# Smaller packs of biases and depthwise weights in a convolution and attention block on eight cores

### Which function is being tuned?

```python
# x: (4, 32, 48, 48)
x = gelu(ln2d(conv1x1(inp, p1_w, p1_b), n1_g, n1_b))
x_cnn, attn_in = jnp.split(x, 2, axis=1)                 # 16 channels each
x_cnn = gelu(dwconv3x3(x_cnn, dw_w, dw_b))
pooled = x_cnn.mean(axis=(2, 3), keepdims=True)
ch_ia = jax.nn.sigmoid(conv1x1(gelu(conv1x1(pooled, ci_w1, ci_b1)), ci_w2, ci_b2))
# inside attention_cc(attn_in, ch_ia, ...):
qkv = dwconv3x3(conv1x1(x, qkv_w, qkv_b), qdw_w, qdw_b)  # zero padding AFTER qkv_b is added
q, k, v = jnp.split(qkv, 3, axis=1)
# channel attention over pairs of channels, a spatial gate, a 1x1 convolution, a residual,
# a gated feed-forward, and then a second block (a state-space layer in four directions and an MLP)
```

### What does the change do?

The packs are laid out anew. `w_cnn` no longer has 192 columns of its own in pack_q: its values sit in the third block of `qkv_dw`, in rows where q, k and v have zeros, and GpSimd takes them out into `cnn_taps` by a product with a column of ones and zeros. The bias taps become 19 of 32 rows for each of the four tiles, so that `bias_in` and `bias_dw` have 96 columns each instead of 384. The mask `tap_valid` is no longer loaded: GpSimd forms it from a factor for image rows (24 columns) and one for image columns (12 columns). pack_b goes from 80 rows of 1056 columns to 128 rows of 309 (330.0 KB to 158.2 KB), and pack_q from 848 columns to 576 (424 KB to 288 KB).

```diff
-BIAS_ROWS = TILES * 2 * TAPS * TAPS + 1
-B_ROWS = 80
+BIAS_ROWS = 2 * TAPS * TAPS + 1
...
-PACK_B = [("bias_in", 3 * P), ("bias_dw", 3 * P), ("tap_valid", HALF)]
-PACK_Q = [("center", C), ("w_cnn", TAPS * 2 * C), ("qkv_in", 3 * CH), ("qkv_dw", 3 * TAPS * 2 * C)]
+PACK_B = [("bias_in", 3 * C), ("bias_dw", 3 * C), ("seen_h", HH), ("seen_w", G), ("qkv_in", 3 * CH), ("center", C), ("cnn_rows", 1)]
+PACK_Q = [("qkv_dw", 3 * TAPS * 2 * C)]
...
         # TensorE
-            pe.wait_ge(bias_ready, 1)
+            pe.wait_ge(bias_ready, 2)
             for g in (Q, K, V):
-                mm(bank(CONV_BANK[g]), w_bias[0:BIAS_ROWS, g - 1], part("tap_valid")[0:BIAS_ROWS], start=True, stop=False)
+                for t in range(TILES):
+                    mm(bank(CONV_BANK[g], HALF, Q4[t]), part("bias_in")[Q4[t], C * (g - 1):C * g], tap_valid[Q4[t]], start=True, stop=False)
...
-            pe.wait_ge(loaded["pack_q"], 16)
             pe.wait_ge(qkv_ready, 1)
             convolve(Q)
             pe.wait_ge(qkv_ready, 2)
             convolve(K)
+            pe.wait_ge(cnn_ready, 1)
             convolve(CNN, (0,))
...
         # VectorE
-            dve.wait_ge(loaded["pack_q"], 16)
+            dve.wait_ge(loaded["pack_b"], 16)
             v.tensor_tensor(blocks(center32[:]), part("center").unsqueeze(1).broadcast_to([P, R, C]), blocks(diagonal[:]),
                             ALU.mult).then_inc(center_ready, 1)
...
         # GpSimd
             pool.wait_ge(loaded["pack_b"], 16)
             g.tensor_tensor(part("bias_in"), part("bias_in"), part("bias_dw"), ALU.mult).then_inc(bias_ready, 1)
+            g.tensor_tensor(grid(tap_valid[:]), part("seen_h").unsqueeze(2).broadcast_to([P, HH, G]),
+                            part("seen_w").unsqueeze(1).broadcast_to([P, HH, G]), ALU.mult).then_inc(bias_ready, 1)
             pool.wait_ge(loaded["pack_q"], 16)
             for n in range(3):
+                if n == 2:
+                    g.tensor_scalar(cnn_taps[:], part("qkv_dw")[:, 2 * TAPS * 2 * C:], part("cnn_rows"), None, ALU.mult).then_inc(cnn_ready, 1)
+                    pool.wait_ge(cnn_ready, 1)
                 wide_w = part("qkv_dw").rearrange("p (g t o) -> p g t o", g=3, o=CH)[:, n]
                 narrow = part("qkv_in")[:, CH * n:CH * (n + 1)].unsqueeze(1).broadcast_to(list(wide_w.shape))
                 g.tensor_tensor(wide_w, wide_w, narrow, ALU.mult).then_inc(qkv_ready, 1)
```

More of the change, by code:

```diff
@@ L76 @@
 PACKS = {"pack_a": PACK_A, "pack_x": PACK_X, "pack_b": PACK_B, "pack_q": PACK_Q, "pack_r": PACK_R, "pack_c": PACK_C, "pack_d": PACK_D}
-def pack_rows(name):
-    return B_ROWS if name == "pack_b" else P
 def columns(pack):
@@ L124, in build @@
         where = {n: columns(pack)[0] for n, pack in PACKS.items()}
-        held = {n: sb(n + "_sb", [pack_rows(n), columns(pack)[1]]) for n, pack in PACKS.items()}
+        held = {n: sb(n + "_sb", [P, columns(pack)[1]]) for n, pack in PACKS.items()}
         def part(name):
@@ L151, in build @@
         w_p1, diagonal, center32, mean32 = (sb(n, [P, P]) for n in ("w_p1", "diagonal", "center32", "mean32"))
+        tap_valid = sb("tap_valid", [P, HALF])
+        cnn_taps = sb("cnn_taps", [P, TAPS * 2 * C])
         ones, p1_seen, p1_mean, b_p1 = sb("ones", [P, C]), sb("p1_seen", [P, C]), sb("p1_mean", [P, 1]), sb("b_p1", [P, 1])
@@ L218, in build @@
         w_qkv = part("qkv_dw").rearrange("p (g k a m) -> p g k a m", g=3, k=TAPS, a=2)
-        w_cnn = part("w_cnn").rearrange("p (k a m) -> p k a m", k=TAPS, a=2)
-        w_bias = part("bias_in").rearrange("p (g m) -> p g m", g=3)
+        w_cnn = cnn_taps[:].rearrange("p (k a m) -> p k a m", k=TAPS, a=2)
         w_conv = part("conv_dw").rearrange("p (k b m) -> p k b m", k=TAPS, b=3)
@@ L255, in build @@
         (idle_ready, zeroed, masked, center_ready, mean_ready, xg_ready, moved, left_ready, small_ready, w1g_ready, prep_ready, prep_taken,
-         cen_ready, sq_ready, var_ready) = map(sem, [
+         cen_ready, sq_ready, var_ready, cnn_ready) = map(sem, [
             "idle_ready", "zeroed", "masked", "center_ready", "mean_ready", "xg_ready", "moved", "left_ready", "small_ready", "w1g_ready",
-            "prep_ready", "prep_taken", "cen_ready", "sq_ready", "var_ready"])
+            "prep_ready", "prep_taken", "cen_ready", "sq_ready", "var_ready", "cnn_ready"])
         (rs_ready, tn_ready, xb_ready, bias_ready, qkv_ready, conv0_ready, cg_ready,
@@ L1105, in lay_out @@
 def lay_out(v, turned):
-    packs = {n: np.zeros((pack_rows(n), columns(pack)[1]), np.float32) for n, pack in PACKS.items()}
+    packs = {n: np.zeros((P, columns(pack)[1]), np.float32) for n, pack in PACKS.items()}
     where = {name: (packs[n], at) for n, pack in PACKS.items() for name, at in columns(pack)[0].items()}
@@ L1138, in lay_out @@
     A("eps_b")[:] = EPS_B
-    cnn = A("w_cnn").reshape(P, TAPS, 2, 2, CH)
     q_dw = A("qkv_dw").reshape(P, 3, TAPS, 2, 2, CH)
@@ L1148, in lay_out @@
                     for o in range(CH):
-                        cnn[C * r + o, k, a, ph, o] = dw[o, 0, k, kw]
+                        q_dw[C * r + o, 2, k, a, ph, o] = dw[o, 0, k, kw]
                     for n in range(3):
@@ L1153, in lay_out @@
         A("qkv_in")[C * r + CH:C * (r + 1)] = qkv.T
-    b_in = A("bias_in").reshape(B_ROWS, 3, TILES, 2, CH)
-    b_dw = A("bias_dw").reshape(B_ROWS, 3, TILES, 2, CH)
-    valid = A("tap_valid").reshape(B_ROWS, HH, G)
+        A("cnn_rows")[C * r:C * r + CH] = 1.0
+    b_in = A("bias_in").reshape(P, 3, 2, CH)
+    b_dw = A("bias_dw").reshape(P, 3, 2, CH)
     for tile in range(TILES):
@@ L1160, in lay_out @@
             for t in range(TAPS * TAPS):
-                row = (2 * tile + ph) * TAPS * TAPS + t
+                row = C * tile + ph * TAPS * TAPS + t
                 for n in range(3):
-                    b_in[row, n, tile, ph] = L0("qkv_b")[CH * n:CH * (n + 1)]
-                    b_dw[row, n, tile, ph] = qdw[CH * n:CH * (n + 1), 0, t // TAPS, t % TAPS]
+                    b_in[row, n, ph] = L0("qkv_b")[CH * n:CH * (n + 1)]
+                    b_dw[row, n, ph] = qdw[CH * n:CH * (n + 1), 0, t // TAPS, t % TAPS]
                 h = HH * c + np.arange(HH) + t // TAPS - 1
                 w = R * np.arange(G) + 2 * a + ph + t % TAPS - 1
[L1167 to L1171, removed]
+                A("seen_h")[row] = (h >= 0) & (h < H)
+                A("seen_w")[row] = (w >= 0) & (w < W)
+        row = C * tile + BIAS_ROWS - 1
+        for n in range(3):
+            b_in[row, n] = L0("qdw_b")[CH * n:CH * (n + 1)]
+        b_dw[row] = 1.0
+        A("seen_h")[row] = A("seen_w")[row] = 1.0
     cat_cnn, cat_attn = (A(n).reshape(P, TILES, 2, C) for n in ("cat_cnn", "cat_attn"))
```

### What did one profiled run look like?

How to read it: one execution, slowest core, us unless ns; L and a number is a source line. 1 busy time by engine, 2 the same in 40 slices (tenths; PEclk the granted TensorE clock), 3 DMA queues, 4 the chain that set the end, 5 groups by cost and what they waited for, 6 DMA issues and landing times.

```text
span 72.5 us, 1880 instructions; the slowest of 8 cores (71.9 to 72.5 us)
## 1 busy us (share of the span) xinstructions
PE 63.9 (88%) x794; PEld 38.0 (52%) x794; DVE 38.2 (53%) x103; ACT 42.9 (59%) x75; POOL 8.6 (12%) x19
## 2 busy tenths in 40 slices
PE   5999995997989998999997999999898899979540
PEld 2185974663685765654892455433533335478310
DVE  3330528997498223423957003542998993794040
ACT  3305893026355596448977904916979799427930
POOL 7100546194600000000000000000000000000000
PEclk9999999999999999999999999999999999999999
DMA  0888999500000000000000000000000000000002
GB/s 0 194 113 227 294 325 290 218 12 0 0 5 9 0 0 0 0 0 0 0 0 5 9 0 0 9 0 0 0 0 0 0 9 0 9 0 0 0 0 81
DMA packets 1400, 3.28 MB, mean 45 GB/s; under 512 B 288, under 2 KB 800, under 8 KB 1392
## 3 DMA queue, kind: packets, MB, share of 16 engines
q1 hardware_dynamic: 1248, 3.02, 15.1%
q10 hardware_dynamic: 144, 0.15, 0.6%
HBM read 3.02 MB, written 0.15 MB: 44 GB/s over the span
## 4 chain that ended last, share of the span: by engine, by line
PE 52%; DMA 14%; DVE 13%; ACT 11%; issue 3%; SPq 2%; ACTq 1%; DVEq 0%
DMA pack_r_sb<-pack_r 14%; PE ps L532 8%; PE ps L523 5%; PE ps L562 4%; PE ps L547 3%; PE ps L490 3%; PE ps L311 3%; ACT dt L768 3%; PE ps L541 3%; PE ps L358 2%; PE ps L513 2%; PE ps L622 2%; PE ps L322 2%; PE ps L416 2%; ACT L812 2%
## 5 line engine op out<-in xcount | busy, mean ns | idle before, releaser
L358 PE MATMUL ps<-xa,pack_q_sb 128*32 128x288 f32 x48 | 6.4, 407 | 0.8 <-DVE xb L862 0.8
L532 PE MATMUL ps<-x_tok,pack_d_sb 64*64 64x288 f32 x96 | 7.0, 412 | 0.1
L358 PE MATMUL ps<-xb,pack_q_sb 128*32 128x288 f32 x48 | 6.4, 407 | 0.0
L1009 DVE SCALAR_TENSOR_TENSOR yb<-xc,pack_c_sb,zs 128x576 f32<-128x576 f32 x4 | 3.2, 814 | 5.9 <-ACT xc L760 5.9
L311 PE MATMUL ps<-idle 128*128 128x128 f32 x40 | 5.7, 282 | 0.0
L311 PEld LDWEIGHTS ps<-idle 128*128 128x128 f32 x40 | 5.1, 191 | 0.9 <-issue 0.6
L532 PEld LDWEIGHTS ps<-x_tok,pack_d_sb 64*64 64x64 f32 x96 | 3.2, 132 | 3.5 <-issue 2.2
L760 ACT ACTIVATE xc<-ps,pack_c_sb 128x576 f32<-128x576 f32 x4 | 3.0, 741 | 3.3 <-PE ps L532 3.3
L318 PE MATMUL ps<-const-bfloat16-1.0 128*128 128x512 bf16 (+1 forms) x12 | 4.1, 517 | 0.8 <-PEq L1240 0.8
L358 PEld LDWEIGHTS ps<-xa,pack_q_sb 128*32 128x32 f32 x48 | 3.0, 110 | 2.4 <-DVE xa L860 1.0
L768 ACT ACTIVATE dt<-ps,pack_c_sb 128x576 f32<-128x576 f32 x4 | 2.7, 737 | 2.5 <-PE ps L547 2.5
(11 more groups left out here) (205 smaller groups left out, 137.3 us busy)
## 6 DMA issues: line engine op xcount, KB each, us to landing
pack_r_sb<-pack_r SPq DMA_DIRECT2D x1, 966.5 KB, 10.2
pack_d_sb<-pack_d SPq DMA_DIRECT2D x1, 544.0 KB, 11.1
pack_q_sb<-pack_q SPq DMA_DIRECT2D x1, 424.0 KB, 8.0
pack_c_sb<-pack_c SPq DMA_DIRECT2D x1, 373.5 KB, 11.5
pack_b_sb<-pack_b SPq DMA_DIRECT2D x1, 330.0 KB, 6.4
pack_x_sb<-pack_x ACTq DMA_DIRECT2D x1, 144.0 KB, 3.0
pack_x_sb<-pack_x SPq DMA_DIRECT2D x1, 144.0 KB, 2.8
out<-fin SPq DMA_DIRECT2D x2, 72.0 KB, 1.6
```

What stands on the lines that cost most here:

```text
L358: last = mm(bank(CONV_BANK[g], HALF, slice(C * t, C * (t + 1))), weights[:, k, a], (xb if a else xa)[:, HH * c + k:HH * (c + 1) + k, 0:G], ...
L532: last = mm(bank(2 * SLOT[d] + kind, HALF, part_rows(h)), w_conv[rows, k, block], window(d, k)[rows], start=(begins and k == 0), stop=(k = ...
L1009: v.scalar_tensor_tensor(out=yb[:, d], in0=xc[:, d], scalar=part("D"), in1=zs[:, d], op0=ALU.mult, op1=ALU.mult).then_inc(g_ready, 1)
```

### How long did it take before?

| | us |
|---|---|
| time, median of 2 runs | 74.41 |
| the profiled execution's own time | 74.32 |
| its span, slowest core (core 2) | 72.5 |
| spans of the eight cores | 71.9 to 72.5 |
| TensorE busy | 63.9 (88%) |
| VectorE / ScalarE / GpSimd busy | 38.2 / 42.9 / 8.6 |
| pack_b, 330.0 KB, issue to landing | 6.4 |
| pack_q, 424.0 KB, issue to landing | 8.0 |
| pack_r, 966.5 KB, issue to landing | 10.2 |
| share of the chain that ended last that is pack_r's transfer | 14% |

### Faster or slower?

Run time stayed within half a per cent, down by 0.45%.

| | before | changed |
|---|---|---|
| median, executions side by side | 74.66 us (35) | 74.36 us (36) |
| ratio, 95% interval | | 0.9955 (0.994 to 0.997) |
| the profiled execution's own time | 74.32 us | 74.49 us |
| its spans, eight cores | 71.9 to 72.5 us | 70.7 to 72.7 us |
| median of those eight spans | 72.2 us | 71.75 us |

The change makes the kernel about 0.34 us faster (0.0045 of 74.66 us). Ratios, and from here on mean spans over several executions, leave out executions more than 1.5% above the fastest of the same kernel (here one or two, in the experiments up to half; in nearly all of them one or two cores ended late).

The account below looks back on a forecast made before the run. Convolutions on TensorE wait for VectorE's copy into xb, and VectorE's chain to the dot products waits 0.30 us for pack_r. The sum was -0.30 us, of which some 0.05 us may be lost: 74.15 us, range 73.75 to 74.55 us.

Parts of the forecast that it names:

- Cause of the gain: DMA queue: 171.8 KB off pack_b and 136 KB off pack_q land pack_r about 1.0 us earlier, before VectorE wants it.
- Only 0.30 us of it on the path: VectorE, done with center at 12.50 us, waits 0.30 us for pack_r; only that wait is on the path.
- The other 0.7 us is lost behind the copy into xb: Of pack_r's 1.0 us, 0.7 us gains nothing, as TensorE's convolutions at 12.40 us wait for VectorE's copy into xb.
- VectorE's chain then moves up: VectorE's chain up to the dot products moves up by up to 0.30 us; TensorE's idle 0.37 us can take that up.
- The added work lies in slack: GpSimd: bias product about 0.3 us, mask about 0.8 us, bias_ready near 9.1 us; cnn_taps, some 0.6 us, before 12.4 us.
- 24 small passes overlap: TensorE's bias matmuls, 24 passes of 32 rows instead of 6, overlap in four groups: about 1.5 us, 0.82 us to spare.
- the case in which they ran one after another: Small passes take 0.24 us each, 5.8 us; convolutions start near 15.8 us, time 77.8 us; chance of over 2% slower 0.03.
- The bytes: pack_b shrinks by 171.8 KB (330.0 to 158.2), ahead of pack_r in the queue.

Follow-up runs that it names:

- second trace of the changed kernel: Changed kernel, unedited, traced again in one set of rounds with the moved conv_dw product, on another chip; ratio 0.9895 (0.9821 to 0.9969) to the kernel before.
- second series: Last pair of runs, on another chip: changed kernel as it is, 0.9895 of the kernel before, and with the conv_dw product moved after y, 0.9796.

### Why was the prediction right, and what it missed?

The kernel was forecast at 74.15 us, 0.26 us below the 74.41 us known then, with 73.75 to 74.55 us as its range; it came to 74.36 us, and side by side with the kernel before it is 0.34 us faster (ratio 0.9955, 0.994 to 0.997). Direction, size and range held. The agreement in size is in part luck: the sum took its one term from a single core of a single execution, and left out one gain and one loss.

- *Cause of the gain: right, and shown.* The step was that fewer bytes ahead of pack_r end VectorE's wait for it. In the first pair of traces pack_r lands 1.1 us earlier on average (forecast 1.0 us), and the wait goes from 0.41 us on average to 0 on all cores; in a second trace of the changed kernel two of eight cores still waited, 0.39 and 0.65 us. With unused columns put back into both packs, and all else as changed, the gain was gone: the mean span of the cores was 72.58 us (0.09 either way), and 72.63 us for the kernel before beside it; the changed kernel had 71.87 us (0.22) beside 72.65 us. The smaller transfers ahead of pack_r are the main cause of the measured outcome. That run brings back everything that the bytes do, so it does not divide the gain between this wait and the copies of the third point.
- *Only 0.30 us of it on the path: near the metric, too small for the other cores.* That was the wait on one core, the slowest of one execution. On the eight cores it was 0 to 1.15 us, and it was longest where x landed first: 1.15 and 0.80 us on the two cores whose first square on ScalarE began at 5.20 and 5.32 us, 0 to 0.45 us on the six where it began at 5.6 to 6.2 us. The cores that waited long were those with time to spare against the slowest, so the mean span fell more than the metric: by 0.56 us in the first pair of traces (72.21 to 71.65 us) and by 0.78 us in the second series (72.65 to 71.87 us), against 0.34 us in the time. Before, the eight spans lay within 0.6 us; in the trace of the changed kernel they spread over 2.0 us.
- *"The other 0.7 us is lost behind the copy into xb": missed, the copy moved too.* The prediction took VectorE's copy into xb, which the first convolution awaits, as fixed. On the core that it read, GpSimd's product of the qkv weights ran beside the copy until 11.99 us, and the copy took 0.72 us; alone it takes 0.45 us. In the changed kernel pack_q landed 1.3 us earlier, and no copy into xb was held: from ScalarE's GELU output to the first convolution it was 2.09 us on average instead of 2.24 us. With the unused columns put back it was 2.30 us. In the second trace of the changed kernel it was 2.25 us, so this part of the gain is not always there.
- *"VectorE's chain then moves up", with the rest of its operations as they were: the step that failed.* This is about two operations that VectorE makes on the weights in that chain: w_even, an addition of two SBUF tiles, and w_f, a product. pack_d lands about 1.0 us earlier as well (9.73 us after issue instead of 10.71 us, means), and GpSimd starts its 1.4 us product of conv_dw on it at once. As the traces read, the wait for pack_r mostly kept the order before: where VectorE started late it was because pack_r was late, and pack_d, next in the queue, was later still, so w_even went first and took 0.56 us on all eight cores of the trace. In the changed kernel VectorE's start follows x, and GpSimd's follows pack_d. On three of eight cores GpSimd was first, and w_even took 1.15 to 1.65 us; those cores were the longest of the execution. With that product moved to about 25 us, w_even took 0.56 us on every core, the stretch from the first convolution matmul to the matmuls that sum the dot products fell from 5.03 us on average (4.75 to 5.47) to 4.75 to 4.79 us, and in one set of rounds the time was 0.9796 (0.9737 to 0.9856) of the kernel before, against 0.9895 (0.9821 to 0.9969) for the change as it is. By the slowest core's span, 72.90 us against 71.97 us, the product where it stands costs the changed kernel 0.93 us (0.35 either way). Most or all of that is not newly lost: in the kernel before the same product held the later operation, w_f (0.57 to 0.98 us instead of 0.27 us), and moving it there brought a ratio of 0.9938 (0.9886 to 0.9991), 0.45 us (0.32 either way) off the slowest core's span and 0.53 us off the mean span, against 0.43 us off the mean span of the changed kernel. So on average over the cores nothing was lost by the new order; that it costs the slowest core more than the old one did is likely, but within the noise.
- *The added work lies in slack: right in the first trace.* GpSimd's bias product took 0.39 us (forecast 0.3), the mask 0.68 us (0.8), cnn_taps 0.77 us (0.6); the biases were ready at 7.6 us, earlier than the 9.1 us forecast, as pack_b landed 1.0 us earlier on average (5.84 to 4.85 us after issue), not 0.5 us. In the first trace none of it was on the chain. In the second trace of the changed kernel the qkv and cnn_taps products, where they came late, ran beside the copy into xb on three of eight cores, which then took 0.73 to 0.79 us; so the slack is not there on every core.
- *24 small passes overlap: right.* They took 1.66 us against 1.72 us for the six wide ones (1.5 us forecast), so the case in which they ran one after another and took the time to 77.8 us did not come.
- *The bytes: a slip without consequence.* pack_b has 154.5 KB, not 158.2 KB, so 175.5 KB and not 171.8 KB went from it; at the same rates the sum stays at about 1.0 to 1.1 us.

What held w_even: in the traces the operation that starts first runs at its own time, and the other ends soon after it. On all six cores of the two traces of the changed kernel where GpSimd's product began ahead, by 0.12 to 0.74 us, w_even ended 0.40 to 0.42 us after the product did. On another core, where w_even began 0.12 us ahead, the product took 1.73 us instead of 1.42 us. The Trainium skill, page "SBUF — State Buffer", section "Who interferes with whom", has a rule for this: a VectorE instruction with two SBUF inputs contends with a GpSimd instruction that reads SBUF, and it calls what they contend for an exclusive lock: the later of the two is blocked, not slowed. The trace agrees, with 1.65 us against 0.56 us and an end that does not depend on how early w_even began. The same section counts tensor_scalar among the operations that can contend in this way; the trace agrees there too, with up to 0.98 us instead of 0.27 us for the w_f product beside GpSimd.

What stays open: how the 0.45% of the result divides between the wait, the copies and what the collision took, since the traces show one execution each, and whether the same change is really worth more in the second series (0.9895); the two intervals, 0.994 to 0.997 and 0.982 to 0.997, overlap.

### What carries over to other kernels?

A wait for a transfer can be what keeps two engines apart. Before taking bytes out of a queue, list what else in it lands earlier, which engine starts on it at once, and which operation of the other engine it will meet; GpSimd work that is needed only much later (here the product was done at 14.5 us and first read at 40.4 us) is better gated on something late than on its load. And where the metric is the slowest of eight cores, read the wait on all of them: the slowest core of one trace is not the slowest of the next, and a wait that is longest on the cores that start early brings the slowest less than the mean.

### What did the runs show of the hardware that was not expected?

The landing of x and that of the weights both vary between the cores of one execution, by 1.3 us each (first square at 5.07 to 6.38 us, pack_r 7.9 to 9.2 us after issue), and not together: one core of a second trace had the earliest x of the eight and waited longest for pack_r. The starts of the conv_dw product and of w_even, 0.1 to 0.8 us apart, thus fall in an order of their own on each core: the conv_dw product came first on three of eight cores in each of the two traces of the changed kernel, and not on the same ones. A hold cost the held VectorE operation up to 1.15 us (1.71 us instead of 0.56 us). A plain copy between SBUF tiles was held too: the copy into xb took 0.72 to 0.79 us on 16 of the 64 cores of the eight traces, while a GpSimd product ran beside it, and 0.45 us where none did.
